# Edge units of 512 edges in 8 slots, in place of 256 edges in 16 slots, in the second message-passing layer

## What was changed

Four groups of 128 edges to a unit instead of two, and eight slots instead of sixteen: the ring still holds 32 groups of 128 rows. All sizes, loop counts and index lists follow from the two constants. The order of the blocks is as before.

```diff
-        self.UK = 2
+        self.UK = 4
         self.UE = self.UK * P
         self.NB = self.NR * -(-self.E // (self.NR * self.B))
         self.NE = self.NB * self.B // self.UE
-        self.SL = 16
+        self.SL = 8
```

## What the kernel has to compute

```python
def _L1_gnn_ref(x, W, M, edge_src, edge_dst):
    self_term = x @ W
    msg = x @ M
    agg = jax.ops.segment_sum(msg[edge_src], edge_dst, num_segments=x.shape[0])
    return jax.nn.relu(self_term + agg)

def _L1_ffn_ref(x, ...):                       # 8 experts, all of them for every node
    w = jax.nn.softmax(mean(x) @ Wr + br)
    h = relu(bn(x @ W1[e] + b1[e])); h = relu(bn(h @ W2[e] + b2[e]))
    y = h @ Wo[e] + bo[e]                      # summed over e with weights w
```

## Where the time went without the edit

| | |
|---|---|
| time, median of 3 runs (lowest, highest) | 5770.33 us (5769.07, 5780.24) |
| profiled execution: its time, its span | 5787.94 us, 5786.2 us |
| sums with experts, first to last gather | 3372.1 to 5733.2 us |
| gathers of that stage (L1770) | 1664, 960 ns each on average |
| one-hot matrices (L2057) | 829, 428 ns each |
| TensorE busy in 4000 to 4500, 4500 to 5000, 5000 to 5500 us | 408, 393, 383 us |
| GpSimd busy in the same | 316, 340, 348 us |

### Profiler output for the unedited kernel

The page is one execution under the profiler, slowest core; times in us unless marked ns, Lnnn a source line. Parts: engine busy times, 40 slices in busy tenths (PEclk is TensorE's granted clock), DMA queues, the critical chain, the costliest instruction groups (busy, mean ns, idle before and its releaser), DMA issues. The chain is left out here.

```text
span 5786.2 us, 95311 instructions
## 1 busy us (share of the span) xinstructions
PE 3958.3 (68%) x17648; PEld 2615.4 (45%) x17779; DVE 2348.6 (41%) x5888; ACT 1585.1 (27%) x4088; POOL 3514.0 (61%) x3481
## 2 busy tenths in 40 slices
PE   3466666667666676622599657888887777877867
PEld 2344445455555555411366423444454444443434
DVE  3444555555555666645122422323222222322321
ACT  1233334344444444411133411111121111111112
POOL 0277777777777777423222157656666666676674
PEclk8687888888898989855699868999999999998998
DMA  2233333333333333211322566544445555565554
GB/s 79 67 100 100 99 99 97 97 97 97 95 96 95 95 94 93 61 29 42 111 85 94 176 209 160 141 126 129 130 132 147 145 141 136 146 162 144 147 159 109
DMA packets 430399, 659.74 MB, mean 114 GB/s; under 512 B 220062, under 2 KB 287757, under 8 KB 430183
## 3 DMA queue, kind: packets, MB, share of 16 engines
q0 software_dynamic: 195008, 576.06, 35.7%
q1 hardware_dynamic: 199662, 50.18, 4.1%
q10 hardware_dynamic: 35641, 32.63, 1.8%
HBM read 597.26 MB, written 62.19 MB: 114 GB/s over the span
## 5 line engine op out<-in xcount | busy, mean ns | idle before, releaser
L567 POOL DMA_INDIRECT attend_bounded_rows<-rows_attention,attend_bounded_idx x1568 | 1685.2, 1075 | 717.2 <-issue 485.7
L1770 POOL DMA_INDIRECT sums_and_experts_rows<-rows_sums,sums_and_experts_idx x1664 | 1597.4, 960 | 817.7 <-issue 489.3
L785 PE MATMUL attend_bounded_accp<-attend_bounded_msg,attend_bounded_oh 128*128 128x260 f32 x3904 | 1184.7, 470 | 330.1 <-DVE attend_bounded_msg L844 328.8
L785 PEld LDWEIGHTS attend_bounded_accp<-attend_bounded_msg,attend_bounded_oh 128*128 128x128 f32 x3904 | 911.2, 239 | 528.3 <-issue 347.1
L1819 PE MATMUL sums_and_experts_accp<-sums_and_experts_rows,sums_and_experts_oh 128*128 x1573 | 591.8, 403 | 450.0 <-issue 183.4
L1958 ACT ACTIVATE sums_and_experts_hid<-sums_and_experts_up,all_aff 128x512 f32<-128x512 f32 (+1 forms) x416 | 311.0, 752 | 1132.4 <-PE sums_and_experts_up L1860 628.7
L744 ACT ACTIVATE attend_bounded_msg<-attend_bounded_rows,attend_bounded_msg 128x64 f32<-128x64 f32 x1952 | 519.2, 337 | 271.5 <-DVE attend_bounded_msg L842 265.7
L1819 PEld LDWEIGHTS sums_and_experts_accp<-sums_and_experts_rows,sums_and_experts_oh 128*128 x1658 | 164.3, 99 | 852.4 <-issue 796.4
L1820 PE MATMUL sums_and_experts_accp<-sums_and_experts_rows,sums_and_experts_oh 128*128 x1658 | 474.8, 286 | 80.4 <-SPq L1786 47.4
L2057 DVE TENSOR_TENSOR sums_and_experts_oh<-sums_and_experts_nodes,all_dst_all 128x256 f32 x829 | 354.9, 428 | 352.4 <-issue 249.2
L844 DVE TENSOR_TENSOR attend_bounded_msg<-attend_bounded_rows,attend_bounded_msg 128x768 f32<-128x768 f32 x488 | 467.8, 959 | 16.9
(11 more groups left out here) (259 smaller groups left out, 3788.2 us busy)
## 6 DMA issues: line engine op xcount, KB each, us to landing
sums_and_experts_rows<-rows_sums,sums_and_experts_idx POOLq DMA_INDIRECT x1664, 3.1
attend_bounded_rows<-rows_attention,attend_bounded_idx POOLq DMA_INDIRECT x1568
experts_gelu_rows<-slot_rows SPq DMA_DIRECT2D x28, 516.0 KB, 3.8
src_runs<-src_units SPq DMA_DIRECT2D x829, 1.0 KB
collect_y<-results POOLq DMA_DIRECT2D x14, 896.0 KB, 7.5
rows_sums<-collect_thirds SPq DMA_DIRECT2D x7, 1344.0 KB, 5.1
sums_and_experts_own<-turned_rows ACTq DMA_DIRECT2D x53, 128.0 KB, 3.0
rows_attention<-project_rows SPq DMA_DIRECT2D x7, 910.0 KB, 4.2
```

The costliest lines, as they stand in the source:

```text
L567: pool.indirect_dma_start(rows[u][:, k, :], None, tab, bass.IndirectOffsetOnAxis(ap=idx[u][:, k:k + 1], axis=0)).then_inc(gathered[u][k * ...
L785: last = pe.matmul(accp[:, 0:H * A], oh[u % 2][h][:, k, :], msg[h][:, k, :, :].rearrange("p h a -> p (h a)"), start=(h == 0 and k == 0), s ...
L1770: pool.indirect_dma_start(rows[k][:, u, :], None, tab, bass.IndirectOffsetOnAxis(ap=idx[:, u, k:k + 1], axis=0)).then_inc(gathered[u], 16)
```

## Forecast, written ahead of the run

The prediction took TensorE's loop cost, not the gathers, to bound the stage from 4000 to 5500 us. Its terms, 70 + 20 - 12 - 8 = 70 us saved, gave 5700 us, between 5645 and 5795.

## On the chip

Change in run time: -1.6%.

The changed kernel takes 5681.69 us (5671.95 to 5690.30, 4 runs), the kernel before 5773.03 us (4 runs): a ratio of 0.984, interval 0.9821 to 0.9859, 91 us less. Its profiled execution took 5690.3 us, with a span of 5688.5 us. Up to the first gather of the stage nothing moved (3372.1 us before, 3370.5 us after); from the first to the last gather the stage took 2361.1 us before and 2266.6 us after.

A forecast was written before the change was run, and what follows sets the result against it.

The forecast's parts named there:

- TensorE, by the cost of its loop, bounds the stage before the change: From 4000 to 5500 us, TensorE's first-matmul waits make 296 us; its loop takes 0.7 to 0.9 us of every unit.
- The gap of a pass does not grow with the unit: In TensorE's loop, a unit of twice the size was assumed to cost as much loop time, 0.7 to 0.9 us.
- The prediction's other way: TensorE's loop cost, mostly address registers of each matmul, doubles with the unit: no gain, about 5810 us; chance of slower 0.20.
- TensorE's waits fall by half, like the passes: From 4000 to 5500 us, passes fall from 829 to about 439, saving TensorE 148 of 296 us.
- GpSimd caps what arrives of TensorE's saving: From 4000 to 5500 us, GpSimd lets through at most 115 us of TensorE's 128; 70 us expected to arrive.
- 70 us were predicted: Gain expected to arrive from 4000 to 5500 us, with the dense blocks waiting for gathers more often.
- the predicted number of gathers in that stretch: From 4000 to 5500 us, gathers including added ones at block ends, for which GpSimd needs about 1385 us.
- 115 had been set: From 4000 to 5500 us, the most of TensorE's 128 us saving that GpSimd lets through, in us.
- 20 were expected: From 3500 to 4000 us, a further gain of about 20 us.
- The first four blocks and block 0, which wait for gathers, lose 12 us: The first four blocks, with no experts beside them, and block 0 wait for gathers and lose ten groups, 12 us.
- slots freed by fours cost 8 us more: In the ring, freeing slots by fours costs some more time, entered in the sum as 8 us.

## Looking back

### Why the prediction was right in direction and range, and where its terms were off

The main cause: before the change most of the 829 passes of TensorE's loop over edge units cost a gap of about 0.71 us on top of their matmuls, and that, not the gathers, set the length of the stage in all but its first four blocks and its last. With units of twice the size there are 438 passes with fewer and smaller gaps, TensorE keeps up with GpSimd, and the stage goes at the rate of the gathers. Four measurements show it (blocks are counted in the order in which they are summed; the last, block 0, is the 49th):

- TensorE's loop alone changed to take two units of 256 edges in a pass, with GpSimd untouched: 5620 us in place of 5778 us.
- TensorE's loop put back to passes of 256 edges in the changed kernel, with the semaphores counted in halves of a slot to match: 5885 us in place of 5682 us.
- With half of the gathers left out the kernel before got only 78 us faster, and its blocks 5 to 48 only 28 us of 1954, so gathers did not bound these; the changed kernel got 349 us faster, so they bound it now.
- GpSimd's wait for free slots in the stage fell from 323.2 us to 30.8 us with the change.

Point by point:

- TensorE, by the cost of its loop, bounds the stage before the change: right. Waits of 0.7 us before most units, hardly ever longer, were the sign; the waits for gathers that the changed kernel shows from 4000 to 5500 us are up to 3.8 us long and uneven.
- The gap of a pass does not grow with the unit: right. A pass of four groups takes 2.01 us, one of two groups 1.54 us: 0.24 us for each group that was added, less than the 0.325 us of its two matmuls, so the gap even shrank, from 0.71 to between 0.53 and 0.58 us. The prediction's other way, a gap that doubles with the unit because it is address registers of each matmul, is ruled out by this.
- TensorE's waits fall by half, like the passes: this step missed, on the low side. In the changed kernel not half but 65% of TensorE's waits are gone once half of the gathers are left out of both kernels (478 us to 167 us), and its limit lies 368 us lower. In sparse blocks the first groups after the expert work run without any gap: 8 groups before, 20 now. As a sparse block between 4100 and 4900 us has 18 to 30 groups before the change and 20 to 32 after it, 5 to 11 gaps became 0 to 3. The explanation that fits is that the loop ran ahead while the array was still busy with the experts; no run isolated it. The Trainium skill, "Advanced Engine Details and Errata", section Sequencer and Instruction Queues, states that the sequencer pushes engine instructions into a queue and reads on; the trace agrees with gapless groups right behind the expert matmuls, 8 before and 20 after. How deep TensorE's queue is was not measured here.
- GpSimd caps what arrives of TensorE's saving: right, and it kept the miss small. Blocks 17 to 48, nearly the stretch from 4000 to 5500 us for which 70 us were predicted, gained 73 us. That this fits so well is in part luck. TensorE's saving was larger than assumed, while the cap was lower: a gather came every 1.28 us, not every 1.25 us, and for the predicted number of gathers in that stretch (1385 us / 1.25 us, some 1108) that leaves some 80 us of 1500, an estimate, where 115 had been set. Blocks 5 to 16 gained 42 us where 20 were expected: there GpSimd had waited 84 us of 477 for slots, somewhat more of the time than later (220 us of 1477), so more of TensorE's larger saving could arrive.
- The first four blocks and block 0, which wait for gathers, lose 12 us, and slots freed by fours cost 8 us more: the two stretches lost 10 and 7 us, together 17. The 8 us did not show as a loss of their own.

What limits the gain is the number of gathers, which the larger units raise at the block ends, 1760 in place of 1664, and their somewhat longer time. The stage's account on GpSimd from the first gather to the last is: busy time +123 us (92 us for 96 more gathers at 0.96 us, 32 us for a mean of 978 ns in place of 960), gaps between gathers +75 us, waits for TensorE -292 us, together -94 us. TensorE's loop in pairs on units of 256 edges, without the added gathers and with a mean of 961 ns for each, ended 62 us ahead of the changed kernel though its passes are slower (2.3 to 2.45 us for four groups against 2.0). How much of the 62 us is the number of gathers and how much their length was not taken apart.

The Trainium skill, "Perfetto Trace Analysis", section Optimizing DMA Performance, counts a kernel as DMA-bound on the issuing engine where that engine's track is solid DMA slices, and says that these slices are descriptor generation, not data movement. The changed kernel is close to that: from 4000 to 5500 us a gather starts every 1.28 us, with a slice of 0.98 us on average and a gap of 0.30 us, while the 16 DMA engines are busy 58% of the time.

### What to carry to other kernels

A short, even idle time ahead of every pass of a dynamic loop, with data and one-hot matrices lying ready, was the loop's own cost here. Where such a pattern shows, take more work into each pass on that engine alone, before changing the size of what other engines exchange. Ahead of counting such a gain as "half of the gaps", look where the gaps begin behind other long work on the engine: here runs of passes that were gapless for 8 groups became gapless for 20, and in the shortest blocks no gap was left. And state which engine bounds next and at what rate; here TensorE's limit fell by 368 us, but 91 us arrived, because the gathers bound next, and there were 96 more of them.

### What the runs showed of the hardware

Gathers get longer while VectorE makes one-hot matrices in a row. The timeline of GpSimd and VectorE in the changed kernel:

```profile
4765.50 0.95 POOL L1770 DMA_INDIRECT sums_and_experts_rows<-rows_sums,sums_and_experts_idx  x1 [0.30 <-issue]
4766.16 8.69 DVE L2057 TENSOR_TENSOR sums_and_experts_oh<-sums_and_experts_nodes,all_dst_all 128x512 f32 x11 [0.73 <-DVE sums_and_experts_nodes L2046]
4766.76 0.94 POOL L1770 DMA_INDIRECT sums_and_experts_rows<-rows_sums,sums_and_experts_idx  x1 [0.30 <-issue]
4768.00 1.29 POOL L1770 DMA_INDIRECT sums_and_experts_rows<-rows_sums,sums_and_experts_idx  x1 [0.30 <-issue]
...
4772.79 1.29 POOL L1770 DMA_INDIRECT sums_and_experts_rows<-rows_sums,sums_and_experts_idx  x1 [0.30 <-issue]
...
4777.30 0.95 POOL L1770 DMA_INDIRECT sums_and_experts_rows<-rows_sums,sums_and_experts_idx  x1 [0.30 <-issue]
```

During a run of eleven one-hot matrices of 512 columns the first gather takes 0.94 us and the next five 1.29 us each; ahead of the run and behind it a gather takes 0.95 us. The three kernels with such one-hot matrices have a mean of 971 to 978 ns for a gather, the three with 256 columns 958 to 961 ns. That the two engines get in each other's way is what this suggests; it was not isolated. The Trainium skill, "VectorE: DVE Perf Modes", section Two Vector instructions with no wait between them, calls the interface through which a second SBUF input is read one that is shared with GpSimd; the one-hot instruction has two SBUF inputs, and the 1.29 us are in agreement, but no run here took one of them away.

The granted clock in the stage was 0.95 before and 0.92 after. In the changed kernel's dense block at 4767 us TensorE's matmuls take 0.64 us a group behind waits for gathers of 3.5 us, which is the lower of the clock's two levels (768 columns in 0.64 us, 1.2 GHz), in place of 0.325 us at the upper:

```profile
4791.09 0.60 PE L1819 MATMUL sums_and_experts_accp<-sums_and_experts_rows,sums_and_experts_oh 128*128 x1 [3.52 <-SPq L1786]
...
4791.69 0.63 PE L1819 MATMUL sums_and_experts_accp<-sums_and_experts_rows,sums_and_experts_oh 128*128 x1
...
4792.34 0.63 PE L1819 MATMUL sums_and_experts_accp<-sums_and_experts_rows,sums_and_experts_oh 128*128 x1
```

As the gathers bound there, it cost nothing that shows.
